# The output projection of a row of tiles, issued one group of transposes later within the next row

## The diff under test

The step `wo` is put into the list behind the transposes of tile 2 instead of tile 1, in steps 3 to 16 of each group; step 2, which has only tiles 0 and 1, keeps it behind tile 1. All engines follow the list, so the places of the eviction of `wo` and the numbers of the `tslot` banks follow too. No work is added or left out.

```diff
             for j in tiles:
                 steps.append(("pT", i - 1, j))
-                if j >= 1 and projections:
+                if j >= min(2, i - 1) and projections:
                     steps.append(("wo", projections.pop()))
                 products.append((i - 1, j))
                 if len(products) > LAG:
```

## The program it belongs to

```python
q = rms_norm((x @ Wq).reshape(Bx, Sx, H, D), gq)
k = rms_norm((x @ Wk).reshape(Bx, Sx, KV, D), gk)
v = (x @ Wv).reshape(Bx, Sx, KV, D)
...
attn = softmax(where(causal, einsum('bqhd,bkhd->bhqk', q, k) * scale, -inf))
out = einsum('bhqk,bkhd->bqhd', attn, v).reshape(Bx, Sx, H * D)
x = x + out @ Wo
...
out = einsum('ti,hi->th', silu(g) * u, down_w) * down_s   # g, u: scaled products of layernorm(x)
x = x + out
```

## The kernel as it stood

| | |
|---|---|
| time, median of 3 runs | 1519.03 us (1518.82 to 1520.26) |
| the profiled execution's span | 1517.4 us |
| PE busy (TensorE matmul) | 1446.4 us, 95% |
| DVE busy (VectorE) | 1099.7 us, 72% |
| ACT busy (ScalarE) | 976.5 us, 64% |
| POOL busy (GpSimd) | 502.3 us, 33% |
| chain that ended last | PE 86%; DVE 6%; ACT 4%; issue 2%; POOL 1% |

### Profiler output for the unedited kernel

How to read it: one execution, slowest core, us unless ns; L and a number is a source line. 1 busy time by engine, 2 the same in 40 slices (tenths; PEclk the granted TensorE clock), 3 DMA queues, 4 the chain that set the end, 5 groups by cost and what they waited for, 6 DMA issues and landing times.

```text
span 1517.4 us, 28460 instructions
## 1 busy us (share of the span) xinstructions
PE 1446.4 (95%) x8516; PEld 1212.3 (80%) x8516; DVE 1099.7 (72%) x2740; ACT 976.5 (64%) x2350; POOL 502.3 (33%) x624
## 2 busy tenths in 40 slices
PE   5999999999899999999899999999999999998998
PEld 5788878878688888878788888878788888877886
DVE  6787777776677777776677777776787777777555
ACT  5576667666576667766566766766566666665443
POOL 3543333322543332322443332322543332420000
PEclk9999999999999999999999999999999999999999
DMA  4000000000000000000000000000000000001000
GB/s 115 15 2 1 1 2 1 1 1 23 16 2 1 1 2 1 1 1 22 17 2 1 1 2 1 1 1 1 21 1 1 1 1 1 1 1 39 6 23 28
DMA packets 13598, 13.64 MB, mean 9 GB/s; under 512 B 2432, under 2 KB 12160, under 8 KB 13440
## 3 DMA queue, kind: packets, MB, share of 16 engines
q1 hardware_dynamic: 11536, 11.60, 2.5%
q10 hardware_dynamic: 1904, 0.14, 0.1%
HBM read 9.64 MB, written 2.10 MB: 8 GB/s over the span
## 4 chain that ended last, share of the span: by engine, by line
PE 86%; DVE 6%; ACT 4%; issue 2%; POOL 1%; DMA 0%; ACTq 0%; DVEq 0%; POOLq 0%; SPq 0%
PE slot L885 38%; PE outT L885 23%; PE tslot L958 15%; PE tslot L885 8%; DVE outT_lo L803 2%; ACT outT_hi L637 1%; PE slot L887 1%; ACT probs_odd L624 1%; ACT pT_hi L632 1%; DVE block_max L774 1%; PE tslot L937 1%; DVE bn L728 1%; DVE pT_lo L798 0%; DMA x<-in_L_attn_x_dram 0%; DVE probs_even L735 0%
## 5 line engine op out<-in xcount | busy, mean ns | idle before, releaser
L798 DVE TENSOR_TENSOR pT_lo<-tslot,pT_hi 128x512 fp32r<-128x512 f32 x544 | 374.4, 689 | 195.6 <-ACT pT_hi L632 192.5
L632 ACT ACTIVATE pT_hi<-tslot 128x512 fp32r<-128x512 f32 x544 | 326.2, 600 | 214.0 <-PE tslot L958 213.7
L774 DVE TENSOR_REDUCE block_max<-slot 128x1 f32<-128x512 f32 (+3 forms) x640 | 365.0, 603 | 56.1 <-PE slot L885 52.8
L540 POOL TENSOR_SCALAR probs_odd<-probs_odd,row_inv 128x256 f32<-128x256 f32 (+8 forms) x156 | 164.3, 1058 | 378.7 <-DVE row_inv L701 378.6
L540 POOL TENSOR_SCALAR probs_even<-probs_even,row_inv 128x384 f32<-128x384 f32 (+11 forms) x152 | 149.8, 989 | 337.4 <-DVE row_inv L701 337.3
L885 PE MATMUL slot<-kT_hi,qT_lo 128*128 128x512 f32 (+2 forms) x640 | 255.7, 400 | 0.0
L885 PE MATMUL outT<-pT_hi,v_hi 128*128 128x512 f32 x544 | 250.5, 460 | 2.1 <-DVE pT_lo L798 2.1
L885 PE MATMUL slot<-kT_hi,qT_hi 128*128 128x512 f32 (+2 forms) x640 | 241.0, 377 | 9.5 <-ACT probs_even L624 4.8
L624 ACT ACTIVATE probs_odd<-slot,bias,q_scale 128x512 f32<-128x512 f32 (+1 forms) x320 | 236.8, 742 | 15.1 <-DVE scaled_max L787 14.6
L624 ACT ACTIVATE probs_even<-slot,bias,q_scale 128x512 f32<-128x512 f32 (+2 forms) x320 | 222.1, 699 | 26.1 <-DVE scaled_max L787 25.0
L885 PE MATMUL slot<-kT_lo,qT_hi 128*128 128x512 f32 (+2 forms) x640 | 234.7, 367 | 0.0
(11 more groups left out here) (117 smaller groups left out, 2498.7 us busy)
## 6 DMA issues: line engine op xcount, KB each, us to landing
x<-in_L_attn_x_dram SPq DMA_DIRECT2D x4, 512.0 KB, 7.1
w_raw<-in_L_attn_Wq_dram SPq DMA_DIRECT2D x4, 512.0 KB, 4.0
w_raw<-in_L_attn_Wo_dram SPq DMA_DIRECT2D x4, 512.0 KB, 3.8
out_dram<-x SPq DMA_DIRECT2D x16, 128.0 KB, 1.7
w_raw<-in_L_ffn_down_w_dram SPq DMA_DIRECT2D x1, 704.0 KB, 4.1
probs_even<-in_L_ffn_gate_w_dram SPq DMA_DIRECT2D x1, 640.0 KB, 4.4
probs_even<-in_L_ffn_up_w_dram SPq DMA_DIRECT2D x1, 640.0 KB, 5.6
w_raw<-in_L_attn_Wk_dram SPq DMA_DIRECT2D x4, 128.0 KB, 2.2
```

What stands on the lines that cost most here:

```text
L540: nc.gpsimd.tensor_scalar(row, row, row_inv[:, i % 2, h:h + 1], 1.0, ALU.mult, ALU.mult).then_inc(probs_ready, 1)
L632: nc.scalar.activation(pT_hi[:, n % PBUFS, :], bank[:, :], ACT.Copy).then_inc(t_hi, 1)
L774: nc.vector.tensor_reduce(block_max[:, a, h, b:b + 1], bank[:, 0:blocks[b][1]], AX.X, ALU.max).then_inc(max_done, 1)
L798: nc.vector.tensor_tensor(pT_lo[:, n % PBUFS, :], bank[:, :], pT_hi[:, n % PBUFS, :].bitcast(fp32), ALU.subtract).then_inc(t_free, 1)
```

## Expected

The prediction took TensorE, busy 95% of the span, to bound the kernel where the change acts. Its sum was 1519.0 + 3.8 + 1.2 = 1524.0 us, with a range of 1517.5 to 1529.5 us.

## Timing with the edit

The edit cost 0.82% of the run time.

The changed kernel took 1531.88 us (median of four runs, 1529.92 to 1533.49) against 1518.93 us before: the ratio is 1.0082, with a 95% interval of 1.0068 to 1.0096. It is 12.95 us slower, where 5 us had been forecast. The profiled execution spans 1528.1 us, 10.7 us more than that of before.

A forecast was written before the change was run, and what follows sets the result against it.

The forecast's parts named there:

- steps 2 to 5: Rows 2 to 5 of each head group: claimed to hardly change, with no time given to them in the sum.
- steps 8 to 11: Rows 8 to 11: the projection's wait for outT_lo becomes a score bank wait; 206.7 us against 206.76 before, about zero.
- Steps 12 to 15: Rows 12 to 15: the projection waits for pT_lo to free its new bank; 0.24 us lost in 16 rows, 3.8 us.
- Steps 6 and 7: Rows 6 and 7: the projection falls on the query transposes' bank; 0 to 0.3 us in eight rows, about 1.2 us.

## Review

### Why the prediction was too low

The forecast was slower, by 5.0 us, to 1524.0 us; it was 12.95 us, to 1531.88 us. The direction held, the size and the range (up to 1529.5 us) did not: the costs that the prediction named were real, but the largest one was not among them.

Below, step i is the stretch of a head group in which the scores of row i are computed, from the eviction of one row's sums to that of the next; there are four groups, so four of each step.

**The main cause was in steps that the prediction had set aside.** Of steps 2 to 5 it said that they hardly change. Steps 4 and 5 are the dearest: with the projection moved in these two steps of each group alone, the kernel took 1527.34 us against 1519.45 us, 7.9 us of the 12.95 us. There the projection's 1.51 us of matmuls stood ahead of the third head's scores, and after the change stands behind them. The second of these score blocks takes the PSUM bank of the second head's first block, which comes free when that block's exponential has read it: in step 4, 5.07 us after the row's eviction, in both kernels. TensorE used to arrive after 5.79 us; without the projection it would arrive after 4.37 us, waits ("PE slot L852 <- ACT probs_even", 0.60 us) and starts after 5.12 us. By the traces step 4 lost 0.86 us and step 5, where the wait is 0.70 us, 0.91 us. That the bank's release sets this, and not the place of the projection as such, is shown by one more run: with the projection left in its new place in these steps, and the query transposes with the sum of squares issued one head later, so that the exponential started 3.01 and not 4.20 us after the eviction, the wait was gone and the kernel took 1519.18 us against 1519.80 us, the same as before.

**Which step failed.** The step that failed is the one that put rows 2 to 5 at nothing ("hardly change"). The prediction looked for the effect where TensorE waited before, and steps 4 and 5 had no such wait. It asked what the projection would meet in its new place and left out, for these steps, what its old place had covered. The rows for it were in the trace of before: in step 4 of the first group the bank was free at 80.58 us, TensorE came at 81.30 us, 0.72 us to spare, and a piece of 1.51 us was to be taken away: 0.79 us short, and taken eight times 6.3 us, where 7.9 us was measured. The same reckoning was made for steps 8 to 11, and there it was right.

**Steps 12 to 15: right, a little large.** The prediction said that the projection trades its wait for outT_lo (the low half of the evicted row) for one for pT_lo (the low half of the transposed probabilities, read from the bank of the first transposes, which the projection now takes), and loses 0.24 us in each of 16 steps, 3.8 us. With these steps moved alone the kernel lost 3.2 us (0.10 to 0.30%); the sixteen waits for pT_lo are 0.73 us on average, where those for outT_lo had been 0.54 us. In the traces of before and after the loss shows in three of the four steps (0.21 to 0.26 us) and hardly in step 14 (0.02 us), the step from whose rows the 0.24 us had been worked out. There too the first product comes 0.24 us later (3.71 us after the first transposes, it was 3.47 us), but most of it is won back further on: before, the last head's third score block stood behind the exponential that frees its bank, which ended 19.23 us after the row's eviction; after, that exponential ends at 19.21 us and TensorE comes later than that, so that head's four score blocks take 2.75 us and not 2.93 us.

**Steps 8 to 11: right.** The wait for outT_lo was to turn into one for a score bank, for about nothing. The projection's 0.54 us are gone, the scores wait 0.28 to 0.29 us in each of the 16 steps, and the four steps together differ by 0.0 us; in step 11 the way from the first transposes to the first product is 6.16 us, where it was 6.11 us.

**Steps 6 and 7: right in kind, half the size.** The prediction gave them 0 to 0.3 us each, 1.2 us in all, for the bank of the query transposes; the traces show 0.36 and 0.25 us, 2.4 us in all. The wait is there, in the projection's first weight load, which waits 0.34 us in step 6 and 0.18 us in step 7 for the subtraction of the query transposes (qT_lo).

With the sizes of the traces the sum is 7.1 + 2.4 + 2.9 us for steps 4 to 15, 12.4 us, and 1519.0 + 12.4 = 1531.4 us.

The Trainium skill, "Perfetto Trace Analysis", section "Matmuls", asks that independent groups of matmuls rotate through PSUM banks, so that the eviction of one overlaps the matmuls of the next. The traces agree and put a bound to it: in step 4 the rotation of four score banks hides the 5.07 us from the row's eviction to the bank's release only as long as TensorE has that much other work before it comes back to the bank (5.79 us and no wait, 4.37 us and a wait).

### What to carry to other kernels

Before a piece of work is moved, look at both ends: what it waits for at the new place, and for what it bought time at the old one. A stretch with no wait isn't free of limits; read there when each shared buffer comes free and when the bound engine gets to it, and compare the slack with the length of the piece that is taken out. Where buffers rotate, a moved step also gets another buffer, so work out anew whose release it waits for, and do this for every shape of the loop (here the quarters in which tiles 0, 1 and 2 fall), not only for the one with the visible wait.

### What was not expected

Taking 0.68 us of VectorE's work (the query's sum of squares) out of the chain ahead of the exponential that frees the score bank in step 4 brought it forward by 0.05 us only: VectorE then waited 0.45 us for ScalarE's half of the query transposes (qT_hi), and the kernel took 1532.81 us, no less than with the change alone. Taking the query transposes out as well brought 1.19 us. Here two queues fed each other, and shortening one of them alone was worth next to nothing.

A step put earlier for TensorE also came earlier in the other engines' queues: with the transposes of tile 2 and the projection ahead of the third head's scores, VectorE's maximum of that head's first score block, which was done at about 82.73 us, started at 83.79 us, behind a subtraction and the projection's add, and the kernel took 1526.59 us against 1519.80 us. The Trainium skill, "PSUM — Partial Sum Buffer", section "Engine vs sequencer instructions", calls the queues of ScalarE, VectorE and GpSimdE strict FIFO; this delay of 1.06 us agrees.
